# Two stages' split weights made one stage earlier on GpSimd, and two units' products moved ahead of a transposition

## The edit

Two new classes hold the split weights outside of the stages. `ExpertWeights` (all of the experts' matrices, 11 pieces) is filled during `attention0`: the sync engine loads a piece every second unit, and GpSimd makes `hi` (subtracting a zero) in one unit and `lo` in the next, units 4 to 25. `ProjectionWeights` (the second attention's q, k and v matrices, 10 pieces of 512 columns) is filled during `experts` in halves of 256 columns: 40 GpSimd instructions in steps of groups 1 to 5. Only `attention1`'s output matrix and one small piece are still split in `attention1`. In `experts`, TensorE runs the gate and up products of steps 0 and 1 ahead of the first group's score transposition (step -5) instead of at steps 0 and 1.

```diff
+class ExpertWeights:                       # held over attention0 and experts
+        for m in range(2):
+            jobs += pieces(flat(self.w_hi[:, m, :, :]), flat(self.w_lo[:, m, :, :]), a["b_w"][m], wide // 3)
+        jobs += pieces(flat(self.wd_hi[:, :, :]), flat(self.wd_lo[:, :, :]), a["b_wd"], wide // 3)
+        jobs += pieces(self.rw[:, 0, :], self.rw[:, 1, :], a["b_rw"]) + pieces(self.aw_hi[:, :], self.aw_lo[:, :], a["b_aw1T"])
...
 attention0, sync:
+                    i, odd = divmod(a.u - 1, 2)
+                    if not odd and 0 <= i < len(coming.jobs):
+                        if i >= coming.SLOTS:
+                            sp.wait_ge(w_lo_made, i - coming.SLOTS + 1)
+                        sp.dma_start(raw_of(i), coming.jobs[i][2]).then_inc(w_landed[i % coming.SLOTS], 16)
...
 attention0, gpsimd:
+            def split(u):
+                i, low = divmod(u - AFTER, 2)
+                if 0 <= i < len(coming.jobs):
+                    hi, lo, src = coming.jobs[i]
+                    if low:
+                        pool.wait_ge(w_hi_made, i + 1)
+                        pool.tensor_tensor(lo, raw_of(i), hi.bitcast(F32), ALU.subtract).then_inc(w_lo_made, 1)
+                    else:
+                        pool.wait_ge(w_landed[i % coming.SLOTS], 16 * (i // coming.SLOTS + 1))
+                        pool.tensor_tensor(hi, raw_of(i), zero[0:src.shape[0], 0:1].to_broadcast(list(src.shape)), ALU.subtract
+                                           ).then_inc(w_hi_made, 1)
...
                 pool.tensor_tensor(xu, xu, bias_bc[:, :], ALU.add).then_inc(biased.sem, 1)
+                split(u)
...
 experts, sync, at the end of group g:
+                for i in range(2 * g, 2 * g + 2):
+                    if i < len(coming.jobs):
+                        if i >= 2:
+                            sp.wait_ge(c_lo_made, 2 * (i - 1))
+                        sp.dma_start(coming.raw[:, i % 2, :], coming.jobs[i][2]).then_inc(c_landed[i % 2], 16)
...
 experts, gpsimd:
+            def split(n):
+                g, rest = divmod(n - S, S)
+                q, odd = divmod(rest % 10, 2)
+                piece = 2 * g + rest // 10
+                if 0 <= piece < len(coming.jobs) and rest < 20 and not odd and q < 4:
...   (hi half 0, hi half 1, lo half 0, lo half 1, each 128x256, every second step)
             for n in ticks:
-                if n in split_at:
-                    weights.rest(pool, *split_at[n], True)
+                split(n)
...
 experts, scalar and vector:
-                if n in split_at:
-                    weights.scalar(act, *split_at[n])
-                if n in split_at:
-                    weights.rest(dve, *split_at[n], False)
...
 experts, tensor:
-                if n < S and s % (S // 3) == 0:
-                    weights.wait(pe, PREP_JOBS + (len(jobs) - PREP_JOBS) // 3 * (s // (S // 3) + 1))
+                if n == hook["scT"]:
+                    up(0)
+                    up(1)
                 g = due(n, hook["scT"])
...
-                if 0 <= n < TOTAL:
+                if 2 <= n < TOTAL:
                     up(n)
...
 attention1:
-        split_at = {-4: (0, WK), -3: (WK, WV), -2: (WV, len(jobs))}
+        split_at = {-3: (0, 2), -2: (2, len(jobs))}
...
-            weights.sync(sp, 0, 3)
             context(0)
             for dst, src in small:
                 sp.dma_start(dst, src).then_inc(loaded, 16)
-            weights.sync(sp, 3, WK)
             context(1)
-            weights.sync(sp, WK, len(jobs))
+            weights.sync(sp, 0, len(jobs))
...
-                    if u == -2:
-                        weights.wait(pe, WQ)
-                    if u == -2:
-                        weights.wait(pe, WK)
-                    if u == -1:
-                        weights.wait(pe, WV)
```

More of the change, by code:

```diff
@@ L180, in finish_stats, with __init__, split @@
     return vector, scalar, ready
+class ExpertWeights:
+    PIECE = CHUNKS * P * 3 // 8
+    SLOTS = 4
+    def __init__(self, nc, ctx, a):
+        def split(name, shape):
+            return [ctx.enter_context(nc.sbuf_tensor(f"b_{name}_{n}", shape, F32R)) for n in ("hi", "lo")]
+        self.w_hi, self.w_lo = split("w", [P, 2, CHUNKS, P])
+        self.wd_hi, self.wd_lo = split("wd", [P, CHUNKS, C])
+        self.aw_hi, self.aw_lo = split("aw", [P, P])
+        self.rw = ctx.enter_context(nc.sbuf_tensor("b_rw", [P, 2, E], F32R))
+        flat = lambda t: t.rearrange("p s c -> p (s c)")
+        wide = CHUNKS * P
+        jobs = []
+        for m in range(2):
+            jobs += pieces(flat(self.w_hi[:, m, :, :]), flat(self.w_lo[:, m, :, :]), a["b_w"][m], wide // 3)
+        jobs += pieces(flat(self.wd_hi[:, :, :]), flat(self.wd_lo[:, :, :]), a["b_wd"], wide // 3)
+        jobs += pieces(self.rw[:, 0, :], self.rw[:, 1, :], a["b_rw"]) + pieces(self.aw_hi[:, :], self.aw_lo[:, :], a["b_aw1T"])
+        self.jobs = jobs
+        self.widest = wide // 3
 def attention0(nc, earlier, x, stats, ident, headmask, x_in, w_qkvT, w_projT, b_proj, ctx_kT, ctx_v, consts,
-               rows):
+               rows, coming):
     with stage(nc, earlier) as ctx:
@@ L219, in attention0 @@
         blank = sb("blank", [P, 4 * ROW])
+        raw_w = sb("raw_w", [P, coming.SLOTS, coming.widest])
+        zero = sb("zero", [P, 1])
         score_ps = ps("score_ps", [P, FOUR, 2, 2, KEYS0])
@@ L230, in attention0 @@
         values_begun = sem("values_begun")
+        w_landed = [sem(f"w_landed{s}") for s in range(coming.SLOTS)]
+        w_hi_made, w_lo_made = sem("w_hi_made"), sem("w_lo_made")
         blanked, filled = sem("blanked"), sem("filled")
@@ L250, in attention0, with raw_of @@
         DEPTH = 4
+        AFTER = 4
+        def raw_of(i):
+            src = coming.jobs[i][2]
+            return raw_w[0:src.shape[0], i % coming.SLOTS, 0:src.shape[1]]
         block = ctx.block()
@@ L285, in _ @@
                 m.credit(pool)
+            pool.memset(zero[:, :], 0.0)
             pool.memset(blank[:, :], 0.0).then_inc(blanked, 1)
@@ L656, in pieces, with experts @@
             for i in range(0, n, most)]
-def experts(nc, earlier, x, stats, ident, a, gates):
+def experts(nc, earlier, x, stats, ident, a, gates, held, coming):
     tag = "b_"
@@ L705, in tally @@
             return Tally(ctx, tag + name)
-        w_hi, w_lo = (sb(f"w_{n}", [P, MATS, S, P], F32R) for n in ("hi", "lo"))
-        wd_hi, wd_lo = (sb(f"wd_{n}", [P, S, C], F32R) for n in ("hi", "lo"))
-        rw = sb("rw", [P, 2, E], F32R)
+        w_hi, w_lo, wd_hi, wd_lo, rw = held.w_hi, held.w_lo, held.wd_hi, held.wd_lo, held.rw
         before = sb("before", [P, E, E])
@@ L726, in experts @@
         scT = sb("scT", [E, 2, COLS])
-        aw_hi, aw_lo = (sb(f"aw_{n}", [P, P], F32R) for n in ("hi", "lo"))
+        aw_hi, aw_lo = held.aw_hi, held.aw_lo
         ab1, aw2, ab2 = sb("ab1", [AH, 1]), sb("aw2", [AH, KMAX]), sb("ab2", [P, KMAX])
         kcode = sb("kcode", [P, KMAX])
+        zero, zeroed = sb("zero", [P, 1]), sem("zeroed")
         ah = sb("ah", [AH, COLS])
@@ L749, in experts @@
         stored = sem("stored")
+        c_landed = [sem(f"c_landed{s}") for s in range(2)]
+        c_hi_made, c_lo_made = sem("c_hi_made"), sem("c_lo_made")
         gw_in = [sem(f"gw_in{i}") for i in range(WS)]
@@ L752, in experts @@
         vec_stats, act_stats, stats_ready = finish_stats(nc, ctx, tag + "s", stats, mean, rstd, False)
[L754 to L768, removed]
         block = ctx.block()
@@ L792, in _ @@
                 sp.dma_start(dst, src).then_inc(loaded, 16)
-            weights.sync(sp, 0, len(jobs))
             def from_dram(dst, g, e):
@@ L822, in _ @@
             lo_done.credit(pool)
+            pool.memset(zero[:, :], 0.0).then_inc(zeroed, 1)
+            pool.wait_ge(zeroed, 1)
+            def split(n):
[3 more added lines that the diff above has]
+                if 0 <= piece < len(coming.jobs) and rest < 20 and not odd and q < 4:
+                    low, half = divmod(q, 2)
+                    hi, lo, _ = coming.jobs[piece]
+                    cols = slice(half * coming.PIECE, (half + 1) * coming.PIECE)
+                    src = coming.raw[:, piece % 2, cols]
+                    if low:
+                        pool.wait_ge(c_hi_made, 2 * piece + half + 1)
+                        pool.tensor_tensor(lo[:, cols], src, hi[:, cols].bitcast(F32), ALU.subtract).then_inc(c_lo_made, 1)
+                    else:
+                        pool.wait_ge(c_landed[piece % 2], 16 * (piece // 2 + 1))
+                        pool.tensor_tensor(hi[:, cols], src, zero[:, 0:1].to_broadcast([P, coming.PIECE]), ALU.subtract
+                                           ).then_inc(c_hi_made, 1)
             for n in ticks:
-                if n in split_at:
-                    weights.rest(pool, *split_at[n], True)
+                split(n)
                 m = n - 1
@@ L928, in _ @@
                 if g is not None:
-                    weights.wait(pe, PREP_JOBS)
```

(34 more changed lines are left out.)

## The program it belongs to

```python
x = x + L0_xattn(layernorm(x), ctx)   # 16 heads of 8, keys = 64 own + 64 context
x = x + L0_ffn(layernorm(x))          # 8 experts, 336 hidden each:
#   probs = softmax(x @ router_w.T); k = argmax(actor(x)) + 1   (1..6 experts per token)
#   out  += score[e] * ((silu(x @ gate_w[e].T) * (x @ up_w[e].T)) @ down_w[e].T)
x = x + L1_xattn(layernorm(x), ctx)   # 16 heads of 64: q = x @ Wq; k, v = split(ctx @ Wkv); softmax; @ Wout; norm
x = x + L1_ffn(layernorm(x))          # top 2 of 8 experts, and a shared one
```

## Where the time went without the edit

| what | value |
|---|---|
| time, median of 3 runs | 1446.09 us (1445.91 to 1449.4) |
| span of the profiled execution | 1468.5 us |
| busy: TensorE, VectorE, ScalarE, GpSimd | 85%, 72%, 61%, 44% of the span |
| weights of `experts` split, in the profile | about 270 to 295 us, in `experts` itself |
| weights of `attention1` split, in the profile | about 703 to 724 us, in `attention1` itself |

### Its profile

How to read it: one execution, slowest core, us unless ns; L and a number is a source line. 1 busy time by engine, 2 the same in 40 slices (tenths; PEclk the granted TensorE clock), 3 DMA queues, 4 the chain that set the end, 5 groups by cost and what they waited for, 6 DMA issues and landing times. The chain is left out here.

```text
span 1468.5 us, 35946 instructions
## 1 busy us (share of the span) xinstructions
PE 1250.4 (85%) x13401; PEld 1041.2 (71%) x13401; DVE 1054.3 (72%) x2080; ACT 899.3 (61%) x1699; POOL 653.5 (44%) x677
## 2 busy tenths in 40 slices
PE   4999998399999999997599999999997268999880
PEld 3777777278777877786489888888886256787660
DVE  5888888566877687675256678989887369676563
ACT  3888887566565666654355655666654248787660
POOL 2222222145655555564332345556755327165561
PEclk9999999689999999999699999999999669999995
DMA  4222221332213221321210000000000123146646
GB/s 143 93 94 93 94 93 64 116 94 80 73 39 92 80 73 37 94 80 44 86 38 17 10 17 9 17 15 18 24 13 17 44 58 89 48 151 217 203 139 182
DMA packets 88373, 109.64 MB, mean 75 GB/s; under 512 B 13322, under 2 KB 55050, under 8 KB 88202
## 3 DMA queue, kind: packets, MB, share of 16 engines
q1 hardware_dynamic: 83210, 97.05, 21.3%
q0 software_dynamic: 4992, 10.30, 2.1%
HBM read 61.70 MB, written 29.82 MB: 62 GB/s over the span
## 5 line engine op out<-in xcount | busy, mean ns | idle before, releaser
L830 POOL TENSOR_TENSOR b_h_lo<-b_h,b_h_hi 128x512 fp32r<-128x512 f32 x168 | 216.3, 1292 | 179.7 <-ACT b_h_hi L854 179.2
L849 ACT ACTIVATE b_zg<-b_zg 128x512 f32<-128x512 f32 x168 | 97.6, 581 | 82.0 <-PE b_zg L894 81.8
L854 ACT ACTIVATE b_h_hi<-b_h 128x512 fp32r<-128x512 f32 x168 | 105.2, 626 | 65.7 <-DVE b_h L1059 65.6
L1059 DVE TENSOR_TENSOR b_h<-b_zg,b_uw 128x512 f32<-128x512 f32 x168 | 116.2, 692 | 32.1 <-ACT b_zg L849 26.8
L2173 POOL DMA_INDIRECT planes_dram<-d_y_out,d_back x92 | 94.5, 1028 | 93.6 <-DVE d_y_out L2484 68.8
L1052 DVE TENSOR_TENSOR b_uw<-b_zu,b_gw 128x512 f32<-128x512 f32 x128 | 88.2, 689 | 57.7 <-PE b_zu L894 50.9
L2453 DVE TENSOR_TENSOR d_h_lo<-d_h,d_h_hi 128x512 fp32r<-128x512 f32 x124 | 85.1, 689 | 44.6 <-ACT d_h_hi L2214 26.8
L312 POOL TENSOR_TENSOR a_qx<-a_qT,headmask 128x256 f32<-128x256 f32 x64 | 37.9, 612 | 150.3 <-ACT a_qT L347 150.3
L519 DVE TENSOR_REDUCE a_top<-a_score_ps 128x8 f32<-128x1024 f32 x64 | 78.1, 1220 | 18.6 <-PE a_score_ps L410 18.6
L1293 POOL TENSOR_TENSOR c_prob<-c_prob,c_recip 128x512 f32<-128x512 f32 x64 | 65.5, 1044 | 50.9 <-DVE c_recip L1709 50.9
L1716 DVE TENSOR_TENSOR c_oT_lo<-c_oy,c_oT_hi 128x512 fp32r<-128x512 f32 x64 | 43.7, 683 | 58.1 <-ACT c_oT_hi L1421 57.5
(11 more groups left out here) (393 smaller groups left out, 4172.3 us busy)
## 6 DMA issues: line engine op xcount, KB each, us to landing
rows_dram<-a_blank SPq DMA_DIRECT2D x32, 520.0 KB, 3.3
b_gw<-gates_dram SPq DMA_DIRECT2D x64, 256.0 KB, 3.9
d_up_slot<-d_up_tab SPq DMA_DIRECT2D x15, 512.0 KB
d_down_slot<-d_down_tab SPq DMA_DIRECT2D x15, 512.0 KB
d_xg<-rows_dram SPq DMA_DIRECT2D x23, 260.0 KB
b_gm<-gates_dram SPq DMA_DIRECT2D x32, 160.0 KB, 3.8
c_craw<-in_c_ctxT_dram SPq DMA_DIRECT2D x16, 256.0 KB, 3.1
d_pay<-planes_dram SPq DMA_DIRECT2D x12, 256.0 KB, 4.3
```

Source lines behind the costliest of these rows:

```text
L830: pool.tensor_tensor(h_lo[:, m % HS, :], h[:, m % HF, :], h_hi[:, m % HS, :].bitcast(F32), ALU.subtract).then_inc(lo_done.sem, 1)
L849: act.activation(zg_ps[:, n % ZG, :], zg_ps[:, n % ZG, :], ACT.Silu).then_inc(sg_done.sem, 1)
L854: act.activation(h_hi[:, m % HS, :], h[:, m % HF, :], ACT.Copy).then_inc(hi_done.sem, 1)
L1059: dve.tensor_tensor(h[:, n % HF, :], zg_ps[:, n % ZG, :], uw[:, n % 2, :], ALU.mult).then_inc(h_done.sem, 1)
```

## A guess before measuring

The prediction took TensorE, busy nearly all the time later on, to stand still behind weight splits at both stage starts; 1446.1 - 4 (experts) - 11.5 (second attention) + 1 (allowance) = about 1431.5 us, range 1424 to 1440.

## Measured

New time over old: 0.9932, so faster.

The changed kernel takes 1437.95 us (median of 4 runs, 1433.92 to 1439.36); the kernel before, run beside it, takes 1446.06 us. The medians lie 8.1 us apart. The ratio of the runs is 0.9932, with a 95% interval of 0.9913 to 0.9952, which makes 9.8 us, between 7 and 13. The profiled execution took 1433.92 us and its span is 1432.1 us.

The account below looks back on a forecast made before the run.

Parts of the forecast that it names:

- Both stage starts stand still behind weight splitting: At the starts of the experts and the second attention, TensorE waits behind weight splits, 7.77 and 4.48 us in the latter.
- Second attention: 11.5 us: Start of the second attention: waits for first query product and second keys shrink, gaining 7 + 4.5 = 11.5 us.
- Experts' start: 5 us, of which a colder TensorE takes 1 back: Experts' start: transposition and the gates' DRAM trip come 5 us earlier, a colder TensorE may cost 1 us; gain 4 us.
- Pieces in attention0 hidden on GpSimd: First attention: a 128x896 piece costs about 2.3 us and fits into GpSimd's 4.70 us idle per unit.
- Pieces in the experts hidden on GpSimd, 1 us allowed in all: Experts: a 128x256 piece, about 0.65 us, fits 0.81 us idle; 1 us allowed for queued gates and more semaphores.
- The strongest way to the other side, 26 us through late h_lo: Experts: pieces push each h_lo, 40 units grow by 0.65 us, time about 1457 us; chance of slower 0.04.

## Looking back

### Why the prediction was right in its range, and where its sum was off

The kernel became about 10 us faster by the ratio of the runs (0.9932, 0.9913 to 0.9952) and 8.1 us by the medians; 14.6 us had been forecast (1431.5 us, range 1424 to 1440), and 1437.95 us lies near the upper end. Main cause of the outcome: the second attention starts its products with its weights already split, which gained 13.8 us, and the experts' start gained 3.4 us; but the weights' pieces on GpSimd blocked two small VectorE instructions in five groups of the experts, which cost 5.5 us. With that one piece of each group moved by one step, and nothing else, the kernel took 1428.2 us (ratio 0.9883). Two errors of the forecast went opposite ways, a gain put 2 us too small and a cost put 4.5 us too small; that its sum came out so near is in part luck.

- *Both stage starts stand still behind weight splitting.* Right. The second attention's first query product waited 0.7 us instead of 7.8, the second keys' product 0.7 instead of 4.5.
- *Second attention: 11.5 us.* Too small by about 2. From the last h of the experts (the product of gate and up) to the attention's first oT_lo (the rest of its first transposed output) it took 53.4 us on the mean of two profiles, before 67.2 (67.5 and 66.8). With the experts' half of the change alone, the second attention as before, it took 66.9 us, so the gain is that of the weights split ahead. The first wait gave the 7 us that were forecast, and the second 3.7 us (4.48 became 0.74). A third wait, 1.31 us ahead of the next unit's query products, was not in the forecast and went too. From the first query product to the first oT_lo TensorE idled 7.0 us before and 2.0 after; the second and third wait make up these 5 us. The last 1.7 us are products that ran faster: before, after 0.5 us of products from 718 to 723 us, TensorE got a mean granted clock of 0.66 over the next 7 us and ran 34 products in them; after the change it ran 101 in 7 us at 1.0. That the clock is the whole of this last share was not tested by itself.
- *Experts' start: 5 us, of which a colder TensorE takes 1 back.* The first part was right: the first multiplication with the gates came 41.3 us behind the end of attention0 (its last row maximum) instead of 46.8. The second was about 2, so that 3.4 us were left at step 7 (60.3 us against 63.7). With the experts' half of the change alone 2.3 us were left, and the time, 1445.2 us, was that of before within the noise (ratio 0.9993, 0.9982 to 1.0004): this gain is seen in the traces, and by the time alone it is not shown. The prediction noted that the two units' products hold up the transposition and had been hidden before. Putting them back behind it brought step 7 to 55.9 us, a gain of 7.8 us: moving the products ahead cost 4 to 5 us of that stretch. They held the transposition up, so that the first multiplication with the gates came 0.9 to 2.9 us later than in the two kernels with the products put back (40.2 to 42.0 us behind attention0 in four profiles, against 39.1 and 39.3). And then TensorE had nothing to do during the gates' trip: it idled about 4 us, its granted clock fell from 1.0 to 0.5 (2.4 to 1.2 GHz), and the first steps ran at half clock. From that multiplication to step 7 it took 17.8 us in the profile whose clock was back at 1.0 some 4 us later, 20.3 to 20.6 us in the three where that took 9 to 10 us, and 16.8 us with the products put back, where the clock was at 1.0 all the while.

  The Trainium skill, "TensorE: Matmul & The Clock Gate", section "HAM oscillation — how this bites in real kernels", describes this pattern: a wait for a DMA lets the clock fall, and the next burst starts cold. The trace agrees: 0.00 us of products from 291 to 294 us, then a granted clock of 0.50 from 294 to 297 us.
- *Pieces in attention0 hidden on GpSimd.* Right: GpSimd still idled 2.5 to 3 us in a unit with a piece, and attention0 did not grow. The pieces took 1.7 us (hi) and 2.1 us (lo), not 2.3.
- *Pieces in the experts hidden on GpSimd, 1 us allowed in all.* This is the step that failed: the cost was 5.5 us (373.9 us for steps 7 to 167, before 368.4). GpSimd itself had the room that was reckoned: its 27 us of pieces came out of idle time (ahead of the h_lo instructions, which make the rest of h in every step, it idled from step 8 on 161.9 us before and 142.4 after), and h_lo started 0.7 us behind its h_hi in five steps of 168, and at most 0.4 us behind it in all others. What was not looked at is who else runs while GpSimd is busy. VectorE's mask and score, the two small instructions that finish a group's scores, took 0.62 and 1.28 to 1.30 us instead of 0.19 each, because a piece filled the 0.7 us gap in which they had run. VectorE's next h came 1.5 us late by that, 0.46 us were caught up in the same group, and 1.1 us stayed (50.7 us for a group instead of 49.6); 5 x 1.1 = 5.5 us. One step later the same pieces cost nothing (368.4 us).
- *The strongest way to the other side, 26 us through late h_lo.* It did not happen: h_lo waited for a piece by more than 0.4 us in those five steps alone.

The terms as measured, -3.4 + 5.5 - 13.8, make -11.7 us. (attention0 ended 0.9 us earlier on the mean of the two profiles; that is not counted, since the four other kernels with the same pieces in it ended it at 253.0 to 253.9 us, and the kernel before at 253.1 and 254.0.) The times say -9.8 (-12.6 to -6.9), the same within their interval. With the piece moved and the products put back the terms are -7.6 and -13.5, which make -21.1; the times there say -21 (ratio 0.9855, 0.9822 to 0.9887). What there may be of a difference stays open: the part behind the middle of attention1 scatters between 491.5 and 496.1 us in seven of the eight profiles, whatever the kernel, and in the eighth it was 515.1 us.

### What to carry to other kernels

Before work goes to an idle GpSimd, look at which VectorE instructions run in its gaps: idle time of GpSimd is also time in which VectorE may read two tensors from SBUF, and a 0.19 us instruction on the critical chain can come to cost 1.3 us. Place the work beside PSUM-reading VectorE instructions instead; here one step was enough. Work that already hides behind a DMA wait should not be moved ahead of the instruction that starts that wait: it delays the transfer, and then leaves TensorE idle and slow behind it.

### What the runs showed of the hardware

VectorE's 128x32 instructions with two SBUF inputs did not slow down in proportion; in the five groups with pieces they ended 0.05 us after the GpSimd instruction beside them ended, while VectorE's 128x512 instructions with one PSUM and one SBUF input ran in 0.69 us either way. The Trainium skill, "SBUF — State Buffer", section "SBUF: two separate sides", has the rule: GpSimd and a VectorE instruction with two SBUF inputs share one port pair, whoever starts first holds it for its whole instruction, and the other waits. The trace agrees, with 0.62 us beside a piece that ended at 376.32 us and 1.29 us beside an h_lo that ended at 377.66 us.

The granted clock of TensorE rose here on early work and was gone when it was needed: with the products ahead of the transposition the granted clock was 0.90 from 288 to 291 us, as they ended, and 0.50 from 294 to 297 us, when the next work came.
